# Spectral stage in two column halves with next-sample work interleaved, and a re-tiled inverse stage

**Profile.** The page is one execution under the profiler, slowest core; times in us unless marked ns, Lnnn a source line. Parts: engine busy times, 40 slices in busy tenths (PEclk is TensorE's granted clock), DMA queues, the critical chain, the costliest instruction groups (busy, mean ns, idle before and its releaser), DMA issues. The chain is left out here.

```text
span 8670.7 us, 105831 instructions
## 1 busy us (share of the span) xinstructions
PE 7411.1 (85%) x34656; PEld 4564.0 (53%) x34656; DVE 5662.7 (65%) x10505; ACT 3838.0 (44%) x5030; POOL 276.3 (3%) x146
## 2 busy tenths in 40 slices
PE   5888888888888886599999997999999998439887
PEld 2454455444545454366666663666666666435444
DVE  8989999898999986245444445555555554465444
ACT  4666677677777765123323332343343343101111
POOL 0000000000000000100000000000000000000000
PEclk9888898999999887688888888999999999669998
DMA  1111111111112214544444437676676675689998
GB/s 73 65 65 66 65 66 65 66 65 66 66 65 79 78 69 130 100 136 156 135 133 134 137 131 199 165 178 173 162 181 168 166 178 136 226 276 253 258 254 238
DMA packets 780387, 1175.15 MB, mean 136 GB/s; under 512 B 154850, under 2 KB 693842, under 8 KB 759618
## 3 DMA queue, kind: packets, MB, share of 16 engines
q1 hardware_dynamic: 641858, 920.90, 35.8%
q10 hardware_dynamic: 133120, 140.54, 6.2%
q0 software_dynamic: 5120, 110.11, 4.0%
HBM read 706.47 MB, written 464.91 MB: 135 GB/s over the span
## 5 line engine op out<-in xcount | busy, mean ns | idle before, releaser
L432 PE MATMUL a_PS<-a_H,a_band 128*128 128x448 f32 x5120 | 2230.0, 594 | 397.6 <-DVE a_H L537 319.4
L432 PEld LDWEIGHTS a_PS<-a_H,a_band 128*128 128x128 f32 x5120 | 1046.0, 210 | 1422.9 <-issue 1217.7
L1165 PE MATMUL d_PS<-d_N,d_Bd 128*128 128x504 f32 x3072 | 1375.2, 600 | 84.2 <-ACT d_R L1272 59.5
L361 ACT ACTIVATE a_L<-a_PS,a_eps 128x896 f32<-128x896 f32 x1024 | 1024.4, 1000 | 594.9 <-PE a_PS L432 594.0
L1028 DVE SCALAR_TENSOR_TENSOR c_XO<-c_PS,c_XC 128x128 f32<-128x128 f32 x1792 | 495.8, 397 | 765.8 <-PE c_PS L950 762.1
L1165 PEld LDWEIGHTS d_PS<-d_N,d_Bd 128*128 128x128 f32 x3072 | 577.0, 193 | 738.9 <-issue 733.7
L1348 DVE TENSOR_TENSOR d_X<-d_R,d_X 128x504 f32<-128x504 f32 x512 | 347.8, 679 | 877.2 <-ACT d_R L1272 872.9
L370 ACT ACTIVATE a_X<-a_L,a_alp 128x224 f32<-128x224 f32 x1024 | 816.2, 797 | 6.7 <-DVE a_L L546 6.7
L1471 DVE TENSOR_TENSOR e_OUT<-e_PS,e_X 112x224 f32<-112x224 f32 x1024 | 425.6, 532 | 455.0 <-PE e_PS L1426 254.4
L984 ACT ACTIVATE c_XT<-c_PS 128x512 f32<-128x512 f32 x448 | 267.5, 597 | 1006.6 <-PE c_PS L939 1006.5
L1272 ACT ACTIVATE d_R<-d_PS,d_b 128x504 f32<-128x504 f32 x512 | 346.7, 680 | 779.1 <-PE d_PS L1165 667.7
(11 more groups left out here) (183 smaller groups left out, 8373.7 us busy)
## 6 DMA issues: line engine op xcount, KB each, us to landing
d_X<-tmp_x SPq DMA_DIRECT2D x512, 252.0 KB, 5.0
a_X<-in_x SPq DMA_DIRECT2D x32, 3584.0 KB, 19.1
c_XC<-tmp_x SPq DMA_DIRECT2D x448, 256.0 KB, 2.8
tmp_x<-d_X SPq DMA_DIRECT2D x512, 204.8 KB
tmp_x<-a_X SPq DMA_DIRECT2D x32, 3136.0 KB, 17.9
tmp_x<-c_XO SPq DMA_DIRECT2D x32, 3136.0 KB, 19.7
d_XR<-tmp_x ACTq DMA_DIRECT2D x256, 392.0 KB, 5.6
e_X<-tmp_x SPq DMA_DIRECT2D x256, 392.0 KB, 7.3
```

Of the source, the lines that this page charges most:

```text
L361: act.activation(out, PS[:, b0:b0 + 2, 0:2 * W], ACT.Ln, bias=eps[:, 0:1]).then_inc(sem["ln_done"], 1)
L432: last = pe.matmul(PS[:, 2 * (j % 2) + k, 0:2 * W], band[:, pos, :], Hb[:, u % 2, level, y1:y1 + HALF, :].rearrange("p y c -> p (y c)"), s ...
L1165: last = pe.matmul(PS[:, c % 2, 0:NW], Bd[:, c * 3 + s, :], N2[:, c % 4, :, s:s + NY], start=(s == 0), stop=(s == 2))
```

**Old kernel.**

- median of 3 runs: 8670.28 us (8654.77 to 8682.28)
- the profiled execution: 8672.36 us, its span 8670.7 us
- granted TensorE clock, mean over the span: 0.886 of full speed
- busy share of the span: PE 85%, DVE 65%, ACT 44%, POOL 3%
- moved by DMA: 1175.15 MB, 136 GB/s over the span

**Computes.**

```
layer 0: local dimension: min-max scaling, four box sums, log, slope over the scales, batch norm
layer 1: relu( inverse( R1 * forward(x) ) + x @ W.T + b )      32 x 32 modes kept
layer 2: 7 x 7 blur of each channel, relu, scaling
layer 3: inverse( R3 * forward(x) )                            64 x 64 modes kept
forward: cosine transform over columns, real Fourier transform over rows, low modes kept
R * v:   einsum('ijab,ejab->eiab'), complex, mixes the channels of each mode
inverse: Fourier back over rows, cosine transform back over columns
```

**Modification.** In pass c a unit is two blocks, one of the left and one of the right half of the columns (112 each), for one row tile: 14 units of twice the work. `V`, `G` and `UT` by `Di` are arranged so that the left half's modes lie on partitions 0 to 63 and the right half's on 64 to 127: the columns write two PSUM halves by pairs of matmuls with 64 output rows, and the rows take pairs of matmuls 64 partitions deep, into two banks. The columns of the next sample come in 8 chunks of four channels behind units 4 to 11 of this one, all through bank 7. `V`, `Ws` and `XO` exist twice, `UT` once. VectorE takes the statistics of the sample before, four instructions behind each of units 0 to 7, with the deviations behind unit 10 and the scales behind unit 11; it adds the constant to the next sample's modes ahead of unit 3 (`modes`). The loads of `XC` are one transfer for each unit, in a ring of seven units. The zeros come from eight times as many partitions, in pieces an eighth as long.

In pass e the modes lie on 128 partitions, the even channels of the pairs on the lower half and the odd ones on the upper; a pair's two column matmuls are 64 deep in different halves and go to two banks. For this the table R3 is reordered on the host, and `mix_modes` negates in two runs of 16 columns in place of one of 32. `X3` holds a whole sample in four groups of eight channels, each loaded for the next sample when this one's pairs are done with it. A sample is stored by eight transfers in place of two, quarters of the columns.

```
 def pass_spectral(nc, B, d, keep):
     NQ = W // 16
+    PAIRS = NQ // 2
+    UNITS = PAIRS * T
     RING = 7
+    CHUNKS = C // 4
-        XC = z.sb("XC", [P, RING, T, 16 * C])
-        XO = z.sb("XO", [P, T, NP, C, NY])
+        XC = z.sb("XC", [P, RING, 2, 16 * C])
+        XO = z.sb("XO", [P, 2, T, NP, C, NY])
-        V = z.sb("V", [64, W, C])
+        V = z.sb("V", [P, 2, HALF, C])
-        zero = z.sb("zero", [16, NP * C * NY])
+        zero = z.sb("zero", [P, NP * C * NY // 8])
...
+            def body(e, par, prev, nxt):
+                for n in range(UNITS):
+                    sp.wait_ge(sem["f_done"], e * UNITS + (n + 1))
+                    if n + RING < UNITS:
+                        load(e, n + RING)
+                    elif nxt is not None:
+                        load(nxt, n + RING - UNITS)
+                    if n == 0 and nxt is not None:
+                        sp.wait_ge(sem["vps_ready"], e * CHUNKS + CHUNKS)
+                        load_modes(nxt)
                 for t in range(T):
                     r0 = PADR + t * (H // 2)
+                    sp.dma_start(d["x2"][e, r0:r0 + H // 2], XO[ONCE[t], par, t]).then_inc(sem["stored"], 16)
...
+            def over_columns(e, k):
+                if k == 0:
                     pe.wait_ge(sem["ys_ready"], e + 1)
+                after(pe, sem["vev_done"], e * CHUNKS + k)
+                for j in range(4):
+                    for h in range(2):
+                        last = pe.matmul(PS[64 * h:64 * h + 64, 7, j * HALF:j * HALF + HALF],
+                                         UT[:].rearrange("b a h (q c) -> b (a h q) c", c=C)[:, :, 4 * k + j],
+                                         Di[:, h * HALF:h * HALF + HALF], start=True, stop=True)
+                last.then_inc(sem["vps_ready"], 1)
+            def row_sums(e, par, n):
+                p, t = divmod(n, T)
+                after(pe, sem["f_done"], e * UNITS + (n - 1))
+                bank = 2 + 2 * (n % 2)
+                for h in range(2):
+                    rows = slice(64 * h, 64 * h + 64)
+                    pe.matmul(PS[:, bank + h, :], Gr[rows, t, :],
+                              V[rows, par, 16 * p:16 * p + 16, :].rearrange("a y c -> a (y c)"), start=True, stop=False)
+                for h in range(2):
+                    pe.wait_ge(sem["xt_done"], e * (2 * UNITS) + (2 * n + 1 + h))
+                    for j in range(4):
+                        last = pe.matmul(PS[:, bank + h, j * P:j * P + P], XT[:, n % 2, h, j * P:j * P + P], Ws[:, par],
+                                         start=False, stop=(j == 3))
...
+                for n in range(UNITS):
+                    if n + 1 < UNITS:
+                        turn_x(e, n + 1)
+                    elif nxt is not None:
+                        turn_x(nxt, 0)
+                    row_sums(e, par, n)
+                    if nxt is not None and 4 <= n < 4 + CHUNKS:
+                        over_columns(nxt, n - 4)
+                    if prev is not None and n == 9:
+                        pe.wait_ge(sem["st_in"], prev * 2 + 1)
+                        st.pe_mean(pe, ST, once, lambda s: s, sem["st_out"])
+                    if prev is not None and n == 10:
                         pe.wait_ge(sem["st_in"], prev * 2 + 2)
                         st.pe_variance(pe, ST, once, lambda s: s, sem["st_out"])
...
+                for n in range(UNITS):
                     if n == 0:
+                        after(dve, sem["stored"], e * 32 - 32)
+                    if n == 3 and nxt is not None:
+                        modes(nxt)
+                    dve.wait_ge(sem["f_ready"], e * UNITS + (n + 1))
+                    for h in range(2):
+                        q = p + PAIRS * h
+                        for ph in range(NP):
+                            last = dve.scalar_tensor_tensor(
...
                     last.then_inc(sem["f_done"], 1)
+                    if prev is not None:
+                        if n < 8:
+                            for i in range(4 * n, 4 * n + 4):
+                                last = statistics(1 - par, i)
+                        if n == 10:
+                            deviations(prev)
+                        if n == 11:
+                            scales(prev)
+                    if n == 12 and nxt is not None:
+                        weights(nxt, 1 - par)
 def pass_inverse(nc, B, d, keep):
+    LG = 8
+    STORES = 4
-        X3 = z.sb("X3", [R, 4, T, NP, CG, NY])
+        X3 = z.sb("X3", [R, NLG, T, NP, LG, NY])
-        UT = z.sb("UT", [64, 2, 32, 2, 64])
+        UT = z.sb("UT", [P, 2, 32, 2, 32])
...
                 for k in range(2):
+                    half = slice(64 * k, 64 * k + 64)
+                    last = pe.matmul(PS[:, 2 * (cp % 2) + k, 0:W],
+                                     UT[half, par].rearrange("b a h (q c) -> b (a h q) c", c=C // 2)[:, :, cp],
+                                     Di[half, :], start=True, stop=True)
...
                     for t in range(T):
+                        for y0 in range(0, W, W // STORES):
+                            pool.dma_start(d["out"][i * 2 + par, t * R:t * R + R, y0:y0 + W // STORES, :],
+                                           OUT[:, par, t, y0:y0 + W // STORES, :]).then_inc(out_[par], 16)
```

More of the change, by code:

```diff
@@ L874, in load_modes @@
                       .then_inc(sem["ys_in"], 16)
[L876 to L884, removed]
+            def body(e, par, prev, nxt):
+                if e is None:
+                    return
+                for n in range(UNITS):
[7 more added lines that the diff above has]
+                        load_modes(nxt)
                 for t in range(T):
                     r0 = PADR + t * (H // 2)
-                    sp.dma_start(d["x2"][e, r0:r0 + H // 2], XO[ONCE[t], t]).then_inc(sem["stored"], 16)
+                    sp.dma_start(d["x2"][e, r0:r0 + H // 2], XO[ONCE[t], par, t]).then_inc(sem["stored"], 16)
             load_modes(0)
[L891 to L895, removed]
+            for n in range(RING):
+                load(0, n)
+            turns(sp, body)
             sp.wait_ge(sem["stored"], B * 32)
@@ L931, in body @@
                     return
[L933 to L951, removed]
-                    last.then_inc(sem["f_ready"], 1)
@@ L968, in _ @@
             last.then_inc(sem["cst_in"], 1)
+            turn_x(0, 0)
+            for k in range(CHUNKS):
+                over_columns(0, k)
             turns(pe, body)
@@ new lines, in deviations, with scales @@
+            def deviations(prev):
+                dve.wait_ge(sem["st_out"], prev * 2 + 1)
+                st.dve_deviations(dve, steps, ST, sem["st_in"])
+            def scales(prev):
+                dve.wait_ge(sem["st_out"], prev * 2 + 2)
+                st.dve_variance(dve, steps, ST, sem["root_in"])
+                dve.wait_ge(sem["root_out"], prev + 1)
+                st.dve_scales(dve, steps)
+                steps.done(dve.tensor_copy(keep.ab2[:, bass.ds(prev, 1), :].squeeze(1),
+                                           st.ab[:].rearrange("p k g j -> p (k g j)")))
@@ L1033, in body @@
-                    last.then_inc(sem["f_done"], 1)
-                    if more and n == 20:
-                        modes(e + 1)
-                if more:
-                    weights(e + 1)
-                dve.wait_ge(sem["f_done"], e * 28 + 28)
-                for t in range(T):
-                    for g in range(G):
-                        last = dve.bn_stats(st.bn[:, t, g, :],
-                                            XO[:, t, :, 2 * g:2 * g + 2, :].rearrange("p k c y -> p k (c y)"))
@@ L1403, in _ @@
             load_modes(0, 0)
-            for cg in range(4):
-                load(0, cg)
+            for lg in range(NLG):
+                load(0, lg)
             with sp.Fori(0, B // 2 - 1) as i:
```

219 lines of the change are left out of this document (116 added, 103 removed).

**Outcome.** Change in run time: -6.3%.

The changed kernel takes 8130.68 us (median; 8120.98 to 8131.45) beside 8674.67 for the kernel before in the same runs: a ratio of 0.937, 95% interval 0.936 to 0.939, 544 us less. Forecast were 352 less (8320, range 8070 to 8500). The profiled execution has a span of 8129.0 us, 541.7 less than before. By the first transfers of the passes in SP's timeline, pass c gives 355 of that and pass e 185 (it begins 3 us ahead of the window in the earlier trace rows); the work ahead of them and between them takes what it took, within 1 us each. Forecast were 291 and 62.

A forecast was written before the change was run, and what follows sets the result against it. The prediction took pass c as bound by TensorE's successive phases, a third at low clock, and pass e by TensorE and loads. From 8672.4 us it took 291 for pass c and 62 for pass e: 8320, range 8070 to 8500.

The forecast's parts named there:

- the sum of 49.4 us of DMA: Pass e: stores 17.4, loads 23 and modes 9 us a sample, bounds 43 and 59; at busy share 0.95, 52 us.
- my own case: Whole kernel: the main forecast, 8320 us with 8220 to 8430 as its own range, chance 0.55.
- chunk of columns: Pass c, TensorE: 16 passes of 112 columns plus changes of shape, 1.15 to 1.9 us, taken as 1.7.
- sample without DMA waits: Pass c: 14 double units, 8 chunks of columns and 2.8 us for statistics and a wait, 71.3 us.
- VectorE waits for the modes: Pass c, ahead of unit 3: modes queued behind 6.4 MB of stores land at 28 us, VectorE waits 14 us.
- TensorE idle behind it: Pass c: TensorE stands from 17.4 to 28.4 us behind VectorE's wait, 11 us a sample, 6 to 17 by landings.
- first sample: Pass c: with zeros from eight times the partitions, 80 us in place of 184.6, bounds 71 and 120.
- The clock term: Pass c, after the wait for modes: TensorE runs 12 us at half speed, 6 us lost a sample.
- The modes are not late: Rival, pass c: small transfers pass the store, samples take 71.3 us, 238 less, kernel 8082; chance 0.12.
- The clock stays low: Rival, pass c: clock stays 0.50 after the wait until unit 12, 31 us a sample, kernel 8757; chance 0.14.
- The halves don't run side by side: Rival, pass c: row matmuls run one after the other, 0.85 us more a unit, kernel 8452; chance 0.12.
- Pass e comes free of DMA: Rival, pass e: reads and writes overlap better, TensorE's 38 us a sample hold, 222 less, kernel 8160; chance 0.07.

The follow-up runs named there:

- stores apart: Changed kernel with pass c's modes issued ahead of the stores and a sample's two stores issued separately behind next-sample loads: 7944.70 us, ratio 0.917 to the kernel before.
- the first experiment: Changed kernel with pass c's modes for the sample after next issued ahead of this sample's stores in SP's queue: 8013.59 us, ratio 0.925 to the kernel before.
- whole stores: Changed kernel with each half of a sample in pass e stored by one transfer (28,672-byte pieces) in place of four (7,168): 8203.44 us.

**Why the prediction was right and wrong.**

The direction and the range held, and pass c went by the steps forecast. Pass e did not: the step that failed is the sum of 49.4 us of DMA and the 52 us a sample made from it. That the range held is in part luck: the time lies below the 8220 to 8430 of my own case, and inside 8070 to 8500 only because the range was drawn to take in other rivals.

| step | forecast | measured |
|---|---|---|
| double unit, us | 3.92 | 3.91 |
| chunk of columns | 1.7 | 1.36 (a unit with a chunk 5.27, less 3.91) |
| sample without DMA waits | 71.3 | 71.9 (stores apart) |
| VectorE waits for the modes | 14 | 13.8 (193.4 / 14) |
| TensorE idle behind it | 11 | 10.6 (148.9 / 14) |
| lost to the low clock behind the wait | 6 | none seen |
| sample of pass c | 88.3 | 84.9 |
| first sample | 80 | 65.7 |
| pass c | -291 | -355 |
| sample of pass e | 52 | 42.8 |
| pass e | -62 | -185 |

**Pass c.** The wait came where it was put, for the length forecast; that it lies in the stores was shown by taking the modes out from behind them, and the next load after them. The Trainium skill (DMA: Bandwidth & Descriptors, Queues, rings and completion order) had it that one ring serves in order, and the first experiment agrees (19.1 to 4.4 us). But another queue helped little, so order was not the whole reason. By the same section of the Trainium skill an engine goes round the queues that have work, with typically 9 to 17 descriptors at a time. The round is seen in pass e, with one packet of the profile, there one piece, a turn (16 and 16 in 1 us); for the modes of pass c no run shows it apart.

The clock term was too large in both factors: 5.3 us of work at half speed, not 12, and hidden, for VectorE had unit 3's additions and statistics still to do and needed 4.0 us a unit meanwhile. That is 6 of the 88.3; the waits for late transfers cost 13.0 (84.9 - 71.9) where 11 were put. The 71.9 meet the 71.3 in part by errors that cancel: the chunks were 2.7 us cheaper (8 x 0.34), and the clock behind the short stop at unit 10, which the sum did not have, took 2.0. For fourteen samples the difference is 48 us. The first sample adds 14, since zeros and loads were through before the first addition and TensorE never stopped in it.

**Pass e.** Stores (17.4 us) and loads (23) were added up as if they ran one after the other, because the earlier trace rows show 368 GB/s in a store and 254 after it at a DMA share of 1.03 and 1.12, which I read as engines that are full. They were busy, but not at the most that they carry: in the changed kernel a store's turn takes along 1,792 bytes of load, and the same share of 1.03 carries 424 GB/s. A store of 6.42 MB lasts some 19 us at that (12 x 6.42 / 3.99) and takes 1.8 MB of loads along (1.10 x 19.3 / 12); 23.5 of the 42.8 us are left for the rest of the loads and the modes, where I had 32. The edit that does it was named in the forecast, the whole sample of `X3`, but was costed as a better busy share (0.95) and not as loads that ride with the store. The stores in quarters had no term at all, and beside the whole buffer they are worth 65 us. Loads in pieces of 1792 bytes are the smaller part (17 us).

**Rivals.** *The modes are not late*: ruled out by the wait. *The clock stays low*: ruled out by the windows, 1.00 again after 5.3 us of work. *The halves don't run side by side*: ruled out, 1.13 against 1.98 us; the Trainium skill's rule on program order (TensorE: Matmul & The Clock Gate, Part 3), which I had let cost half of the overlap, costs nothing that shows here: 1.98 us for four passes one after the other is 0.5 each, so three steps in place of two would be near 1.5. *Pass e comes free of DMA*: nearest to what happened, with a chance of 0.07. 16 pairs of 2.41 us are 38.6, the shortest sample takes 38.7 and the mean 42.8, so the transfers still cost some 4 us a sample; the argument against it, the share above 1, was the misreading.

**What to carry to other kernels.**

A DMA share near 1 says that the engines have work, not that they carry what they can: compare GB/s and packets by queue before you add transfer times up. When large and small pieces ran at once in this kernel, each queue got a turn for a turn, so what stood at the head of a queue when a big store began decided what the store's time was worth; keep buffers free for large loads there, cut the store into pieces that let them pass, and send small, soon wanted transfers before it, since another queue saved few of them here. And when a wait is taken away, ask at once what was issued behind the same transfer: here it was the next load.

**What was not expected of the hardware.**

- Packets of two queues went one for one (637 to 635, 128 to 128, 519 to 526, and 703 to 700 with loads of 896 bytes) at sizes up to 28,672 bytes.
- A turn of 7,168 and 1,792 bytes took about as long as one of 7,168 and 128: 16 engines x 12 us by 637 and by 678 packets of the store are 301 and 283 ns.
- The clock fell behind stops of TensorE as short as 1.8 us, in ten samples of fourteen, and was back within a few us of work.
- With zeros from 13 partitions in place of 104 the stretch moved 89 GB/s in place of 319, at a busy share of 0.83 and 0.86.
- Why a store with pieces of 28,672 bytes ran at 368 GB/s in total before and at 430 with whole stores and loads of 1,792 bytes stays open.
